# Loading the expert weights of a mixture-of-experts block in one go early on, instead of in four portions along the attention part

## The chip, the cores and the metric

The kernel runs on one core of a Trainium2 chip. The metric is the device time of one execution in microseconds; for the kernel before it is 467.49 us, the median of three runs (466.89 to 467.91). The profile is of one execution.

## What is computed

One transformer block on four sequences ("batches" below) of 512 tokens with 256 features: a modulated layer norm, retention attention with 16 heads, an output projection, and then a layer of eight experts of which each token uses two.

```python
mod = (_silu(L0_c) @ L0_wmod).reshape(L0_c.shape[0], 6, 1, -1)
sa, ca, ga, sb, cb, gb = (mod[:, 0], mod[:, 1], mod[:, 2], mod[:, 3], mod[:, 4], mod[:, 5])
...
h = _layernorm(x, axis=-1) * (1 + ca) + sa
x = x + ga * _L0_attn_ref(h, ...)          # q, k, v, gate, decayed scores, group norm, wo
h = _layernorm(x, axis=-1) * (1 + cb) + sb
x = x + gb * _L0_ffn_ref(h, ...)
...
# the expert layer
top_k_weights, top_k_indices = jax.lax.top_k(gate_logits, TOP_K)      # 2 of 8 experts
h0 = jnp.einsum('bsd,edm->bsem', x, w0_kernel)      # w0, w1: 8 x 256 x 512
h1 = jnp.einsum('bsd,edm->bsem', x, w1_kernel)
inter = jax.nn.silu(h0) * h1
out = jnp.einsum('bse,bsem,emd->bsd', combine, inter, wo_kernel)      # wo: 8 x 512 x 256
```

The weights of one expert are three matrices of 512 KB, so 1.57 MB for one expert and 12.6 MB for all eight.

## The kernel before

The kernel is written engine by engine: each engine has one stream of instructions of its own, in the order in which it is written down, and they wait for each other by semaphores. There is no scheduler.

A setup computes the modulation from `c` and `wmod`. Then TensorE walks over the four batches (L1475 to L1516). For batch b it turns the normed rows (`turn_x`, L1287), projects q and k and the gate (L1294) and v (L1313), computes the states of the chunks of 64 tokens (`state_parts`, L1329), the scores (L1347), the part that comes from the states (`from_states`, L1364) and the values (L1379). Between these stand the later steps of the batch before it, p = b - 1: group norm averages (L1389, L1394), output projection (`out_rows`, L1404), turning the second norm's rows (`turn_h2`, L1414) and the router (L1422). The projections are few, large matmuls; L1329, L1347, L1364 and L1379 are some hundred small ones of 32 to 64 columns and rows for each batch. All of it is unrolled, and only the steady part of the expert phase is a loop.

GpSimd (POOL) in batch b scatters the rows of batch b - 2 to a buffer in memory, `routed`, which is sorted by expert: eight indirect DMAs (L541), after which `scatter_done` counts `h2_free` up. VectorE (DVE) does masks, norms and routing, ScalarE (ACT) activations and copies.

After the four batches the expert phase goes through 39 tiles of 128 rows each: SyncE (SP) loads a tile (L417), TensorE multiplies with the weights of the tile's expert in `we`, and GpSimd adds the results to the output in memory.

All large transfers are issued by SyncE's stream. `load_expert(e)` issues three DMAs (L363), which write the slot of expert e in the tile `we` and count `we_in` up. The first reader of these weights as experts' weights is TensorE at L1598, after the attention part of all four batches, and it waits there for all 24 of them. Two slots serve other ends before: that of expert 7 holds `wmod_s`, which the setup's matmuls read (`setup_pe` reaches 3 with the last of them), and that of expert 6 holds `modrow`, `siluT` and `gch`, the last of which is read in every batch up to the fourth (`states`, L923; then `state_ready` is 4).

SyncE's order before is: the inputs and the attention weights, the modulation rows out to memory (L378, L379) and back (`load_gsc`, L382), and then, for each batch b, a wait for TensorE's first q projection, experts 2b, a wait for the first k projection, expert 2b + 1 (in batch 3 only expert 7), and behind that, for the batch before, `fill_gb` (L394: four DMAs that fill the columns `GB` of `h2`, once `h2_free` allows it), `store_x` (L388: x to the output) and `load_gsc` for the batch after next. Expert 6 comes last, when `state_ready` is 4.

Of the kernel before, what the change touches and what calls it, by code (L numbers as in the profile page):

```python
# [30 lines left out]
B, S, D = 4, 512, 256  # L31
# [5 lines left out]
E, F = 8, 512  # L37
# [18 lines left out]
def front_items():  # L56

    per_batch = [("hT0", "act"), ("hT1", "act"), ("q0", "act"), ("q1", "act"), ("k0", "act"), ("k1", "act"),
                 ("v01", "dve"), ("kd01", "dve"), ("kd23", "dve"), ("v23", "dve"), ("g0", "act"), ("g1", "act")]
    per_batch += [(f"s{u}{j}", "dve") for u in range(SETS) for j in range(PAIRS)]  # L60
    return [(b, n, w) for b in range(B) for n, w in per_batch]
# [52 lines left out]
def adaln_block(nc, x, wq, bq, wk, bk, wv, bv, wg, bg, wo, bo, gn_w, gn_b, gamma,  # L114
                gate_k, w0, w1, wo_e, c, wmod, out):
    ctx = ExitStack()
    with ctx:
# [6 lines left out]
        def sem(name):  # L124
            return ctx.enter_context(nc.semaphore(name))
# [120 lines left out]
        front = Ring(front_items(), ps[2:6], sem("front_full"), {"act": sem("front_act"), "dve": sem("front_dve")})  # L246
# [3 lines left out]
        def sems(names):  # L250
            return [sem(n) for n in names.split()]
# [7 lines left out]
        tanh_c, silu_ready, setup_pe, modT_ready, modrow_ready, bgh_ready, setup_done, par_ready = sems(  # L259
            "tanh_c silu_ready setup_pe modT_ready modrow_ready bgh_ready setup_done par_ready")  # L260
        gb_out, gsc_out, tmpl_out, tmpl_zero = sems("gb_out gsc_out tmpl_out tmpl_zero")
# [6 lines left out]
        x2_out, x2_last, var2, rstd2, h2n_ready, h2m_ready, h2_ready, row_ready = sems(  # L268
            "x2_out x2_last var2 rstd2 h2n_ready h2m_ready h2_ready row_ready")
# [39 lines left out]
        def table(i):  # L309
            return tabi[0] if early(i) else tabi[1]  # L310
# [28 lines left out]
        def wait(eng, pair):  # L339
            if pair is not None:  # L340
                eng.wait_ge(pair[0], pair[1])
# [14 lines left out]
        @block.sync  # L356
        def _(sp):
            def load_x(b):
                sp.dma_start(xs[:, b * NC:(b + 1) * NC, :], x_v[b]).then_inc(x_in[b], 16)

            def load_expert(e):
                for o, w, k, n in we_v:
                    sp.dma_start(we[:, e, o:o + k * n].rearrange("p (k n) -> p k n", k=k),  # L363
                                 w[e].rearrange("(k p) n -> p k n", p=P)).then_inc(we_in, 16)

            sp.dma_start(c_s, c).then_inc(c_in, 16)
            load_x(0)
            sp.dma_start(wmod_s, wmod_v).then_inc(wmod_in, 16)
            for s, d in ((wq_s, wq), (wk_s, wk), (wv_s, wv), (wg_s, wg)):
                sp.dma_start(s[:, :, :], wk_v(d)).then_inc(w_in, 16)  # L370
            for b in range(1, B):
                load_x(b)
            sp.dma_start(wo_s[:, :, :], wk_v(wo)).then_inc(wo_in, 16)
            sp.dma_start(gate_s[:, :, :], wk_v(gate_k)).then_inc(wo_in, 16)

            sp.wait_ge(modrow_ready, 1)
            for m in range(3):
                sp.dma_start(gsc_dram[:, m * D:(m + 1) * D], modrow[32 * m:32 * m + B, :]).then_inc(gsc_out, 16)  # L378
            sp.dma_start(gb_dram, modrow[96:96 + B, :]).then_inc(gb_out, 16)  # L379
            sp.wait_ge(gsc_out, 16 * 3)  # L380
            def load_gsc(b):
                sp.dma_start(gsc[:, b % 2, :], gsc_dram[b].partition_broadcast(P)).then_inc(gsc_in[b % 2], 16)  # L382

            load_gsc(0)
            load_gsc(1)
            def store_x(b, done_sem):
                wait(sp, tail.drains(b, "wo23"))
                sp.dma_start(out_v[b], xs[:, b * NC:(b + 1) * NC, :]).then_inc(done_sem, 16)  # L388

            def fill_gb(b):  # L390

                sp.wait_ge(h2_free, b + 1)
                for t in range(NC):
                    sp.dma_start(h2[:, t, GB:ROW], gb_dram[b].partition_broadcast(P)).then_inc(gb_rows, 16)  # L394


            for b in range(B):
                p = b - 1
                sp.wait_ge(front.full, front.filled(b, "q0"))
                if b < B - 1:  # L400
                    load_expert(2 * b)
                sp.wait_ge(front.full, front.filled(b, "k0"))
                if b == B - 1:
                    sp.wait_ge(gb_out, 16)
                load_expert(2 * b + 1)
                if p >= 0:
                    fill_gb(p)
                    store_x(p, x2_out)
                    if p + 2 < B:
                        sp.wait_ge(h2_ready, p + 1)  # L410
                        load_gsc(p + 2)

            def load_rows(i, s):

                r = sp.value_load(table(i)[0:1, 0, bass.ds(i, 1)], min_val=0, max_val=PAD_ROW)
                sp.wait_ge(row_used, i + 1)
                sp.dma_start(rows[s % 2], routed[bass.ds(r, P), :]).then_inc(row_in[s % 2], 16)  # L417


            sp.wait_ge(state_ready, B)  # L420
            load_expert(E - 2)
            sp.wait_ge(tab_ready, 2)
            sp.wait_ge(h2_free, B - 1)
            for i in range(EARLY):
                load_rows(i, i)
                if i == 1:
                    fill_gb(B - 1)
                if i == 2:
                    store_x(B - 1, x2_last)
                if i == 7:  # L430

                    sp.wait_ge(tmpl_ready, 1)
                    sp.dma_start(routed[PAD_ROW:PAD_ROW + P, :], tmpl).then_inc(tmpl_out, 16)
                    sp.wait_ge(pad_ready, 1)
                    for e in range(E):
                        r = sp.value_load(padi[0:1, e:e + 1], min_val=0, max_val=PAD_ROW - P)
                        sp.dma_start(routed[bass.ds(r, P), :], tmpl).then_inc(pad_out, 16)
            sp.wait_ge(tab_ready, 4)
            sp.wait_ge(tmpl_out, 16)
            sp.wait_ge(pad_out, 16 * E)  # L440
            sp.wait_ge(scattered, 16 * TOPK * NC * B)
            loads = (N_TILES - EARLY) // 4
            with sp.Fori(0, loads) as j:
                for s in range(EARLY, EARLY + 4):
                    load_rows(4 * j + s, s)
            for i in range(EARLY + 4 * loads, N_TILES):
                load_rows(i, i)
            sp.wait_ge(x2_last, 16)
            sp.wait_ge(x2_out, 16 * (B - 1))
            sp.wait_ge(gb_out, 16)  # L450
            sp.wait_ge(added, 16 * N_TILES)
# [1190 lines left out]
```

## Time and profile before

| | |
|---|---|
| median of three runs | 467.49 us (466.89 to 467.91) |
| the profiled execution's own time | 467.91 us |
| its span in the profile | 466.2 us |
| TensorE's matmuls busy | 383.2 us, 82% of the span |
| weight loads of TensorE (beside the matmuls) | 285.6 us, 61% |
| VectorE busy | 268.2 us, 58% |
| GpSimd busy | 229.5 us, 49% |
| ScalarE busy | 159.3 us, 34% |
| moved by DMA | 50.62 MB, 109 GB/s over the span |

The attention part of the four batches takes the first 204 us, the expert phase the rest. "Idle before, releaser" in a row is the time for which an engine stood still just before that group, and what ended it; "issue" there means that the profile shows nothing that the engine waited for. Rows of SPq are DMAs that SyncE issues, and their time is the time to issue them, not to move the data. The granted clock is given as a share of 2.4 GHz, so 0.50 is TensorE's lower level of 1.2 GHz.

### The profile page before, as it was taken

Reading aid. Unit: us, or ns where it says so; the run is one execution under the profiler, and the core shown is the slowest. Engines: PE = TensorE matmul, PEld = TensorE weight load, DVE = VectorE, ACT = ScalarE, POOL = GpSimd, SP = SyncE. Lnnn points to the kernel's source line nnn. Section 1 sums busy time; section 2 is a strip of 40 time slices with the busy share of each in tenths; the row PEclk is TensorE's granted clock in tenths of the full one; section 3 lists DMA queues with packets and bytes.
Section 4 is the critical chain, followed back from the end, with each engine's and each line's share of the span. In section 5 each row is a group of like instructions: output and inputs, shape, how many; then the busy total and the mean of one; then the engine's idle time right before and its main releaser. Section 6 shows DMA issues by size and latency. Waiting matters only on the chain.

```text
span 466.2 us, 11412 instructions
## 1 busy us (share of the span) xinstructions
PE 383.2 (82%) x3872; PEld 285.6 (61%) x3873; DVE 268.2 (58%) x734; ACT 159.3 (34%) x242; POOL 229.5 (49%) x163
## 2 busy tenths in 40 slices
PE   2498699579949985669099986999999999999990
PEld 2355557474649454655066553888888888788870
DVE  4267427554664555654075653577777777777750
ACT  3143162215211621102002112555565555655530
POOL 3033022704581362607051663477777777777752
PEclk9998779768965996558789997999999999999997
DMA  7754054105740178114613784243333343334321
GB/s 240 213 199 144 4 188 175 36 5 200 255 103 28 63 256 185 44 50 160 130 53 68 213 248 104 38 93 77 68 68 70 83 86 68 68 74 90 52 23 23
DMA packets 34814, 50.62 MB, mean 109 GB/s; under 512 B 4932, under 2 KB 21720, under 8 KB 34776
## 3 DMA queue, kind: packets, MB, share of 16 engines
q1 hardware_dynamic: 24536, 36.17, 26.4%
q0 software_dynamic: 8176, 13.65, 13.1%
q10 hardware_dynamic: 2064, 0.28, 0.5%
q8 instruction: 26, 0.43, 0.4%
q14 instruction: 12, 0.10, 0.1%
HBM read 31.93 MB, written 18.16 MB: 107 GB/s over the span
## 4 chain that ended last, share of the span: by engine, by line
PE 63%; DMA 11%; issue 11%; POOL 5%; DVE 3%; ACT 2%; ACTq 1%; SPq 1%; POOLq 0%; DVEq 0%
PE ps L1560 12%; PE ps L1294 9%; PE ps L1541 6%; PE ps L1540 6%; PE ps L1544 6%; DMA out_dram<-wg_s,qd 4%; PE ps L1313 3%; PE ps L1531 3%; PE ps L1552 3%; PE ps L1347 3%; DMA gcol<-in_attn_gamma_dram 3%; PE ps L1404 2%; PE ps L1379 2%; DMA rowbuf<-routed 2%; POOL routed L541 2%
## 5 line engine op out<-in xcount | busy, mean ns | idle before, releaser
L577 POOL TENSOR_TENSOR w_lo<-we,w_hi 128x1024 fp32r<-128x1024 f32 x30 | 74.9, 2496 | 28.3 <-ACT w_hi L733 25.9
L1560 PE MATMUL ps<-we,qeo 128*128 x312 | 76.6, 389 | 1.3 <-ACT qeo L718 0.8
L1560 PEld LDWEIGHTS ps<-we,qeo 128*128 128x128 f32 x312 | 58.5, 193 | 20.3 <-issue 13.1
L718 ACT COPY qeo<-ps 128x512 f32<-128x512 f32 x39 | 22.9, 588 | 130.9 <-PE ps L1552 123.3
L587 POOL DMA_INDIRECT out_dram<-wg_s,qd x30 | 46.9, 1564 | 29.9 <-DMA out_dram<-wg_s,qd 11.5
L495 POOL TENSOR_TENSOR qd<-parts,qdec 128x512 f32<-128x512 f32 x8 | 9.5, 1188 | 71.6 <-ACT parts L652 71.6
L1204 DVE TENSOR_TENSOR w_halves<-we,w_halves 128x1024 fp32r<-128x1024 f32 x30 | 36.8, 1225 | 7.5 <-ACT w_halves L733 7.4
L1531 PE MATMUL ps<-we,xn 128*128 x72 | 39.2, 672 | 2.2 <-DVE xn L1174 2.2
L541 POOL DMA_INDIRECT routed<-h,idx x32 | 32.2, 1007 | 11.5 <-issue 8.8
L1176 DVE CAST rT_halves<-ps 128x256 fp32r<-128x256 f32 x30 | 12.7, 424 | 38.7 <-PE ps L1526 38.7
L733 ACT CAST w_hi<-we 128x1024 fp32r x30 | 31.6, 1052 | 0.0
L733 ACT CAST w_halves<-we 128x1024 fp32r x30 | 31.4, 1047 | 0.0
L1184 DVE SCALAR_TENSOR_TENSOR sm<-sm,ps 128x512 f32<-128x512 f32 x39 | 26.4, 678 | 6.4 <-ACT sm L723 5.9
L1526 PE MATMUL ps<-ident,rowbuf 128*128 128x128 f32 x78 | 15.8, 286 | 16.9 <-DMA rowbuf<-routed 16.9
L1540 PE MATMUL ps<-w_halves,rT_halves 128*128 128x512 f32 x60 | 29.2, 487 | 0.0
L929 DVE TENSOR_TENSOR sm<-ps,dmask 128x512 f32<-128x512 f32 x32 | 19.8, 680 | 16.0 <-PE ps L1347 16.0
L1294 PE MATMUL ps<-hT,wq_s 128*128 128x512 f32 x32 | 21.0, 797 | 8.6 <-ACT hT L643 8.6
L1191 DVE TENSOR_TENSOR sm<-sm,ps 128x512 f32<-128x512 f32 x39 | 26.6, 681 | 2.2 <-PE ps L1531 1.6
L1540 PE MATMUL ps<-w_hi,rT_halves 128*128 128x512 f32 x60 | 26.2, 436 | 0.0
L1541 PE MATMUL ps<-w_hi,rT_halves 128*128 128x512 f32 x60 | 23.7, 395 | 0.0
L723 ACT ACTIVATE sm<-ps 128x512 f32<-128x512 f32 x39 | 23.6, 605 | 0.3 <-PE ps L1531 0.3
L1541 PE MATMUL ps<-w_halves,rT_halves 128*128 128x512 f32 x60 | 23.6, 394 | 0.0
(210 smaller groups left out, 740.3 us busy)
## 6 DMA issues: line engine op xcount, KB each, us to landing
rowbuf<-routed SPq DMA_DIRECT2D x39, 260.5 KB, 2.9
we<-in_ffn_w_kernel_dram SPq DMA_DIRECT2D x16, 512.0 KB
we<-in_ffn_wo_kernel_dram SPq DMA_DIRECT2D x8, 512.0 KB
routed<-z SPq DMA_DIRECT2D x9, 260.5 KB, 3.7
xs<-in_attn_x_dram SPq DMA_DIRECT2D x4, 512.0 KB, 14.2
h<-gb_dram SPq DMA_DIRECT2D x16, 128.0 KB, 6.5
out_dram<-xs SPq DMA_DIRECT2D x4, 512.0 KB, 8.4
we<-in_wmod_dram SPq DMA_DIRECT2D x1, 1536.0 KB, 7.3
```

The costliest lines, as they stand in the source:

```text
L541: g.indirect_dma_start(routed, bass.IndirectOffsetOnAxis(ap=idx[:, k, t:t + 1], axis=0), h2[:, t, :], None).then_inc(scattered, 16)
L577: g.tensor_tensor(w_lo[1], expert_up(e, 1), w_hi[1].bitcast(F32), ALU.subtract)\
L587: g.indirect_dma_start(out, bass.IndirectOffsetOnAxis(ap=meta[s % 4][:, TOK - D:TOK - D + 1].bitcast(I32), axis=0), ey[s % 2], None, compu ...
L733: a.copy(w_hi[which], expert_up(e, which)).then_inc(w_hi_ready[which], 1)
L1191: v.tensor_tensor(ein[s % 2], eth[s % 2], up_ps[s % 2][1][:, :], ALU.mult).then_inc(in_done, 1)
L1204: v.tensor_tensor(w_lo[0], expert_up(e, 0), w_hi[0].bitcast(F32), ALU.subtract)\
L1294: last = mm(front.bank(b, n)[:, :], s[:, k, ft * P:(ft + 1) * P], hT[:, k, :], start=k == 0, stop=k == FT - 1)
L1531: last = mm(up_ps[s % 2][which][:, :], rT[s % 2][:, k, :], weights(e, (which * FT + k) * F, F), start=k == 0, stop=k == FT - 1)
L1540: mm(dst, rT_hi[s % 2][:, k, :], w_hi[which][:, k * F:(k + 1) * F], start=k == 0, stop=False)
L1541: mm(dst, rT_lo[s % 2][:, k, :], w_hi[which][:, k * F:(k + 1) * F], start=False, stop=False)
L1544: last = mm(dst, rT_hi[s % 2][:, k, :], w_lo[which][:, k * F:(k + 1) * F], start=False, stop=k == FT - 1)
L1560: last = mm(down_ps, eit[s % 2][:, k, :], weights(e, 2 * FT * F + k * D, D), start=k == 0, stop=k == KF - 1)
```

## The change

Only SyncE's stream changes. Directly behind the first two `load_gsc`, experts 0 to 5 are issued with no wait between them, then, after a wait for the setup's matmuls and for the store of `gb`, expert 7. The waits for the q and k projections of each batch are gone, and the loop over batches keeps `fill_gb`, `store_x` and `load_gsc` alone. Expert 6 stays where it is. The numbers of transfers and of bytes are the same.

```diff
             load_gsc(0)
             load_gsc(1)
+            for e in range(E - 2):
+                load_expert(e)
+
+            sp.wait_ge(setup_pe, 3)
+            sp.wait_ge(gb_out, 16)
+            load_expert(E - 1)
+
...
-            for b in range(B):
-                p = b - 1
-                sp.wait_ge(front.full, front.filled(b, "q0"))
-                if b < B - 1:
-                    load_expert(2 * b)
-                sp.wait_ge(front.full, front.filled(b, "k0"))
-                if b == B - 1:
-                    sp.wait_ge(gb_out, 16)
-                load_expert(2 * b + 1)
-                if p >= 0:
-                    fill_gb(p)
-                    store_x(p, x2_out)
-                    if p + 2 < B:
-                        sp.wait_ge(h2_ready, p + 1)
-                        load_gsc(p + 2)
+            for b in range(B - 1):
+                fill_gb(b)
+                store_x(b, x2_out)
+                if b + 2 < B:
+                    sp.wait_ge(h2_ready, b + 1)
+                    load_gsc(b + 2)
```

SyncE's stream in the first batch, before (each row is a DMA with its target, source and shape; `front_full` counts TensorE's finished projections):

```order
L382 DMA gsc<-gsc_dram 128x768
L363 DMA we<-in_ffn_w_kernel_dram 128x2x512 [waits front_full]
L363 DMA we<-in_ffn_w_kernel_dram 128x2x512
L363 DMA we<-in_ffn_wo_kernel_dram 128x4x256
L363 DMA we<-in_ffn_w_kernel_dram 128x2x512 [waits front_full]
L363 DMA we<-in_ffn_w_kernel_dram 128x2x512
L363 DMA we<-in_ffn_wo_kernel_dram 128x4x256
L363 DMA we<-in_ffn_w_kernel_dram 128x2x512 [waits front_full]
```

and the same place of the changed kernel:

```order
L382 DMA gsc<-gsc_dram 128x768
L363 DMA we<-in_ffn_w_kernel_dram 128x2x512 x2
L363 DMA we<-in_ffn_wo_kernel_dram 128x4x256
L363 DMA we<-in_ffn_w_kernel_dram 128x2x512 x2
L363 DMA we<-in_ffn_wo_kernel_dram 128x4x256
L363 DMA we<-in_ffn_w_kernel_dram 128x2x512 x2
L363 DMA we<-in_ffn_wo_kernel_dram 128x4x256
```

The third expert, which waited for batch 1, now follows the second with nothing between them, and so do the next three.

SyncE's stream from the middle of batch 2 to the last expert, before:

```order
L382 DMA gsc<-gsc_dram 128x768 [waits h2_ready]
L363 DMA we<-in_ffn_w_kernel_dram 128x2x512 [waits gb_out,front_full]
L363 DMA we<-in_ffn_w_kernel_dram 128x2x512
L363 DMA we<-in_ffn_wo_kernel_dram 128x4x256
L394 DMA h<-gb_dram 128x256 [waits h2_free]
L394 DMA h<-gb_dram 128x256 x3
L388 DMA out_dram<-xs 128x4x256 [waits tail_dve]
L363 DMA we<-in_ffn_w_kernel_dram 128x2x512 [waits state_ready]
L363 DMA we<-in_ffn_w_kernel_dram 128x2x512
```

and of the changed kernel:

```order
L382 DMA gsc<-gsc_dram 128x768 [waits h2_ready]
L401 DMA h<-gb_dram 128x256 [waits h2_free]
L401 DMA h<-gb_dram 128x256 x3
L395 DMA out_dram<-xs 128x4x256 [waits tail_dve]
L363 DMA we<-in_ffn_w_kernel_dram 128x2x512 [waits state_ready]
L363 DMA we<-in_ffn_w_kernel_dram 128x2x512
```

Expert 7 has left the place between `load_gsc` and `fill_gb`; `fill_gb`, `store_x` and expert 6 keep their order and their waits.

## Rows read from the trace of the kernel before

**Rows 1.** The page: instruction transfers in the table of DMA queues
```profile
q8 instruction: 26, 0.43, 0.4%
```

**Rows 2.** Chain that ended last, batch 0: start us, us, what
```profile
41.06 1.15 issue
...
48.78 1.27 issue
50.05 1.47 PE ps L1379 x87
51.52 2.27 issue
...
58.18 3.78 PE ps L1294 x4
```

**Rows 3.** Stretches: length, busy of PE, PEld, DVE, ACT, POOL, PEclk, DMA share, GB/s
```profile
42.21:50.05 7.84, 6.21 (x255) 5.19 (x254) 7.13 (x12) 2.08 (x4) 0.51 (x1) 0.78 0.02 4
50.06:53.78 3.72, 1.46 (x128) 1.30 (x128) 0.44 (x1) 0.00 (x0) 0.00 (x0) 0.90 0.02 4
```

**Rows 4.** A stretch of one microsecond in batch 0, same columns
```profile
43.00:44.00 1.00, 0.66 (x26) 0.29 (x16) 1.00 (x3) 0.25 (x1) 0.00 (x0) 0.50 0.06 16
```

**Rows 5.** Chain that ended last, batches 2 and 3
```profile
133.52 4.24 issue
...
138.98 1.90 PE ps L1414 x8
...
177.47 4.10 issue
```

**Rows 6.** Stretches that hold 256 TensorE instructions and end with those stalls
```profile
129.16:137.75 8.59, 3.21 (x127) 2.76 (x128) 6.93 (x17) 2.08 (x4) 6.89 (x4) 0.64 0.49 117
175.25:181.56 6.31, 1.86 (x139) 1.53 (x130) 2.62 (x10) 0.92 (x2) 1.35 (x2) 0.82 0.70 77
```

**Rows 7.** SyncE's DMA issues in order of time: start us, us, line, what
```profile
27.73 0.94 SPq L363 DMA_DIRECT2D we<-in_ffn_w_kernel_dram  x2
...
61.99 0.88 SPq L363 DMA_DIRECT2D we<-in_ffn_w_kernel_dram  x2
...
74.42 0.39 SPq L388 DMA_DIRECT2D out_dram<-xs  x1
...
127.19 1.78 SPq L394 DMA_DIRECT2D h<-gb_dram  x4
...
174.11 1.77 SPq L394 DMA_DIRECT2D h<-gb_dram  x4
...
178.19 0.93 SPq L363 DMA_DIRECT2D we<-in_ffn_w_kernel_dram  x2
```

**Rows 8.** Stretches around the loads of experts 0 and 1
```profile
28.00:32.00 4.00, 4.00 (x12) 2.04 (x11) 0.80 (x9) 3.38 (x6) 2.61 (x3) 1.00 0.87 281
32.00:36.00 4.00, 4.00 (x24) 3.38 (x23) 2.21 (x5) 0.10 (x1) 0.98 (x1) 1.00 1.05 387
36.00:40.00 4.00, 4.00 (x118) 2.04 (x117) 2.36 (x11) 2.09 (x4) 1.50 (x2) 1.00 0.90 312
```

**Rows 9.** The stretch of 256 TensorE instructions that ends with the stall at 41.06
```profile
39.07:42.20 3.13, 1.63 (x129) 1.33 (x129) 1.83 (x5) 1.27 (x2) 2.99 (x3) 1.00 0.14 43
```

**Rows 10.** GpSimd's instructions in order of time, batch 2
```profile
114.32 1.21 POOL L541 DMA_INDIRECT routed<-h,idx  x1 [0.18 <-issue]
115.83 1.42 POOL L541 DMA_INDIRECT routed<-h,idx  x1 [0.30 <-issue]
117.56 0.96 POOL L541 DMA_INDIRECT routed<-h,idx  x1 [0.30 <-issue]
...
127.74 1.27 POOL L522 TENSOR_TENSOR wob<-wo_s,gsc 128x512 f32<-128x512 f32 x1 [2.89 <-DMA routed<-h,idx]
...
134.88 3.28 POOL L514 TENSOR_TENSOR h<-h,gsc 128x1024 f32<-128x1024 f32 x1
```

**Rows 11.** The same view, batch 3
```profile
174.29 1.27 POOL L522 TENSOR_TENSOR wob<-wo_s,gsc 128x512 f32<-128x512 f32 x1 [2.35 <-DMA routed<-h,idx]
```

## The prediction

> **What bounds the kernel now.** I read the profile in this order: the chain that ended last, to see what the attention part waits for; TensorE's stretches, to see what its unexplained pauses have in common; then SyncE's issues beside the DMA share, to see which transfers lie under them. The change touches only when transfers run, so the question is who shares the DMA engines with them.
>
> In batch 0 the chain is TensorE alone, and it is broken by pauses called "issue", of 1.15, 1.27 and 2.27 us, in the midst of runs of equal small matmuls [rows 2]. No semaphore stands there: the loops of L1347 and L1379 wait only before their first instruction. What they have in common is their distance. From the end of the first to the end of the second TensorE ran 255 matmuls and 254 weight loads, which with three instructions of its sequencer is 512, two times 256; from there to the end of the third it is 128 + 128 = 256 [rows 3]. The page shows 26 transfers of instructions with 0.43 MB, 16.5 KB each [rows 1], and a microsecond of batch 0 in which nothing else is moved shows exactly one of them: 16 GB/s over 1 us is 16 KB, at 0.06 of 16 engines, so one DMA engine for one microsecond [rows 4]. So TensorE's program comes in blocks of 256 instructions, each by one transfer, and where the instructions are small TensorE is through with a block before the next one is there. The next block is fetched only after the one before it was begun: the stretch from one block's start to the next takes 3.7 us for 1.5 us of matmuls, and the two stretches before it 7.84 us [rows 3]. From 39 to 54 us this, and not arithmetic, sets the pace of batch 0, and nothing else runs that could take its place: batch 1's first projection, at 58.18, stands behind it on TensorE [rows 2].
>
> Two pauses are longer: 4.24 us in batch 2 and 4.10 us in batch 3 [rows 5]. The 256 instructions before each of them, to its end, took 8.6 and 6.3 us [rows 6], where the same number took 3.7 us in batch 0. What differs is the DMA share of the stretch: 0.49 and 0.70 instead of 0.02. In batch 2 it is `fill_gb` (issued from 127.19) and the store behind it; in batch 3 these two from 174.11 and expert 6 from 178.19 [rows 7]. So I read: a block of instructions that is fetched while SyncE's queue is full comes 2.6 us (6.3 - 3.7) to 4.9 us (8.6 - 3.7) later than one on idle DMA engines.
>
> **The change, step by step.** (1) Issue and stream. Before, experts 0 and 1 were issued from 27.73, when their waits were already fulfilled, and expert 2 only at 61.99 [rows 7]. So experts 0 and 1 stay where they are, and 2, 3, 4, 5 and 7, five times 1.57 = 7.9 MB, now follow them at once. The stream of 0 and 1 with the two `gsc` loads (0.79 MB) was 281, 387 and 312 GB/s over three stretches of 4 us, 3.9 MB, with the DMA engines at 0.87 to 1.05 of their time [rows 8]. At 330 to 350 GB/s seven experts need 32 us, from about 30 to about 62 us. Where the DMA share was 0.02 from 42 to 54 us it will be full.
>
> (2) Cost in batch 0. Four block changes lie between 39 and 54 us, and each sets the path. The first begins at 39.07 and ends at 42.20 [rows 9]. It was fetched when expert 1's last transfers still ran, and yet took 3.1 us; but those ended at about 40, and now they don't end. Its cost lies between 0 and 2.6 us; I take the middle, 1.3 us. The other three (two within the 7.84 us to 50.05, one to 53.79) ran on idle DMA engines and now run in the full stream. No row shows a block fetched in a steady stream of expert weights and nothing else. The bounds are 0, from [rows 9], and 4.9 us, from the stretch in batch 2. I take 2.6 us each, since the stretch in batch 3 is the one with an expert's load in it and the highest share. That makes 3 x 2.6 = 7.8 us. Stretched so, the starts of the blocks come at about 43.5, 50, 56.5 and 63 us, so the last fetch still falls within the stream, just. Nothing hides it: no other engine's result is what TensorE lacks there. The granted clock in these stretches is 0.78 and 0.90 of 2.4 GHz; longer pauses will lower it, but the matmuls of a block need less than the block's wait, and the first projections of batch 1 came after a pause before too.
>
> (3) The fifth block after these begins beyond 68 us in batch 1, whose large projections take several microseconds for few instructions; a fetch that comes 3 us late has cover there. If that cover were gone it would cost another 2.6 us.
>
> (4) Gains in batches 1 to 3. The streams of experts 2 and 3 (62 to 73 us), 4 and 5, and 7 disappear. Nobody on the chain waited for one of them, and TensorE wants the experts only after 204 us. What they touched is GpSimd's scatter in batch 2: the descriptor work of one indirect DMA took 1.42 us under experts 4 and 5 against 0.96 us of the others, and the last landing was waited for 2.89 us, against 2.35 us in batch 3 [rows 10, 11]. Together with a first one of 1.21 us, that is 0.25 + 0.46 + 0.54 = 1.25 us at most by which `h2_free`, and `fill_gb` behind it, could come earlier in batch 2. `fill_gb` is what the block's fetch in 129 to 138 us collides with, so the pause of 4.24 us may end earlier. But right behind it, at 138.98, L1414 needs h2 of GpSimd's L514, which ends at 134.88 + 3.28 = 138.16 [rows 5, 10]: no more than 0.8 us can be won there. In batch 3 the scatter's last wait is already the short one, and I allow 0.3 us. I take -0.5 us for all of this, between 0 and -1.1. The pause of 4.10 us in batch 3 stays, since `fill_gb`, the store and expert 6 keep their waits.
>
> (5) At nothing: SyncE's own order. `fill_gb` of batch 0 now lands behind expert 7, at about 65 us; the scatter that needs it is in batch 2, after 114 us. The removed waits save SyncE time it doesn't need. The two added waits are for things done by 27 us. If the queue makes SyncE wait with issuing, only `fill_gb` and the store of batch 0 are behind it, and the latter isn't due before 74 us.
>
> **Sum.** 467.91 + 1.3 + 7.8 - 0.5 = 476.5 us for an execution like the profiled one. That one was 0.42 us over the median of its runs, so I say 476.1, rounded 476 us.
>
> The Trainium skill's page "Runtime: NRT & Kernel Launch", section "Instruction fetch mechanics", says the same of the blocks, 16 KiB and 256 instructions fetched while the page before runs, but of the cost that it is "one DMA tail-bump, mostly hidden". This trace doesn't agree in its small matmuls, where 1.15 to 4.24 us are left open at single crossings. By that rule the change would cost nothing in batch 0, which is rival A below.
>
> **Rivals.** (A) The fetch isn't slowed by a stream of large reads; what slowed it in batches 2 and 3 was `fill_gb`, which reads one row of memory for 128 partitions and moves only 77 to 117 GB/s. For it: [rows 9], 3.1 us at the end of expert 1's stream; against it: expert 6 is in the 6.3 us of [rows 6]. Then step (2) is 0, step (4) between 0 and -0.8, and the time 466.7 to 467.5 us, for the most part no difference that a measurement shows. The skill's page "DMA: Bandwidth & Descriptors", section "Queues, rings and completion order", has each DMA engine take turns between its queues packet by packet; by that, a single instruction transfer waits for one packet of the stream and not for the stream, which is this rival, and the 8.6 us of batch 2 don't look like it.
>
> (B) The fetch is slowed as in batch 2, by 4.9 us: 4 x 4.9 = 19.6 us, less 0.5, on 467.5: 486.6 us. For it: a queue that is full all the time, where in batch 3 it filled only in part. Against it: in batch 2 the DMA engines moved 117 GB/s at 0.49 share, so the single descriptor was slow; in the expert stream they move three times as much in the same time, and whatever stands ahead of the fetch goes by faster.
>
> (C) Faster: as in (A), and the scatters end earlier by the full amount of step (4), 1.1 us: 467.5 - 1.1 = 466.4 us, perhaps 0.5 less if L514 itself runs quicker. Its place is GpSimd's L541 in batches 2 and 3. It decides only if the blocks of batch 0 come less than 0.05 us late each, since four of them have 1.1 - 0.94 us to share before the gain can no longer be told; that the cap of 0.8 us would have to be reached in full speaks against it.
>
> **How the numbers follow.** A measurement of this kernel can tell about 0.2% from no change, 0.94 us. The forecast, fetches in the stream late by 1 to 3.5 us each: 0.63, with 470 to 481 us of its own. (B) and what lies between: 0.14, 481 to 488 us. (A): 0.15. (C): 0.08. So slower 0.77, same 0.15, faster 0.08. The range takes in (A) and most of (B): 466.8 to 486.6 us.
>
> **What would show it.** In the changed kernel's profile TensorE's pauses at 41, 49 and 52 us should be longer by some 1.3 to 2.6 us each, with a fourth one between the first two, still at multiples of 256 instructions, the DMA share from 42 to 60 us near 1.0, batch 1's first projection at about 67 us instead of 58.2, and from there on everything the same distance apart as before, within 1 us. Steps (4) and (5) show in GpSimd's L541 of batch 2 at 0.96 us each and the pause of batch 2 at 3.5 to 4.3 us. Wrong it would be if the pauses of batch 0 kept their lengths while the DMA share is full (A), or if batch 1 or 2 lost or won more than 1.5 us by themselves: then another engine's instructions or data depend on the stream, which I have not seen.

## The result and the profile after

The changed kernel takes 481.25 us (median of four runs, 478.86 to 482.39) against 467.7 us (median of four of the kernel before), a ratio of 1.028 with a 95% interval of 1.022 to 1.033. It is 13.5 us slower; 8.5 us were forecast. The profiled execution took 477.89 us, less than any of these four, with a span of 476.2 us, 10.0 us more than before. Here and below a ratio and its interval compare only the fast runs of two kernels (those within 1.5% of a kernel's fastest), while a median is of all runs, so the two can differ; the profiles of front_two, no_fill and calm are of executions above that line.

The chain that ended last, batch 0 of the changed kernel (lines are four lower here: L1360 is L1364, L1375 is L1379, L1290 is L1294):

```profile
40.33 1.68 issue
...
45.64 2.79 issue
48.42 0.71 PE ps L1360 x32
...
52.52 2.40 issue
54.91 2.04 PE ps L1375 x127
56.96 4.43 issue
...
65.78 3.78 PE ps L1290 x4
```

It answers to [rows 2]: four pauses in place of three, 11.3 us together where 4.7 us were. Batch 1's first projection comes at 65.78 instead of 58.18. The stretches from the end of one pause to the end of the next (columns as in [rows 3]):

```profile
42.02:48.42 6.40, 3.62 (x128) 3.05 (x127) 4.64 (x8) 2.08 (x4) 0.00 (x0) 0.73 1.07 374
48.42:54.91 6.49, 4.09 (x127) 3.45 (x127) 2.49 (x4) 0.00 (x0) 0.00 (x0) 0.56 1.07 371
54.91:61.39 6.48, 2.04 (x128) 1.80 (x128) 0.00 (x0) 0.00 (x0) 0.00 (x0) 0.50 0.94 318
```

Each holds one block of 256 instructions, with one or two lost or of the sequencer, and each takes 6.4 to 6.5 us whether its matmuls take 2.0 or 4.1 us. DMA moves 374, 371 and 318 GB/s meanwhile, where it moved 4 in [rows 3].

The traces also hold the instruction transfers themselves (queue q8, 16 KB each), and they say where in a block the time went. In the kernel before, the blocks begun at 42.21, 46.15, 50.05 and 53.79 us have their transfer start 1.0 to 1.6 us later (at 43.76, 47.35, 51.09 and 55.09 us). In the changed kernel those begun at 42.02, 48.42 and 54.91 us have theirs 3.8 to 4.1 us later (45.92, 52.47 and 58.67 us). The transfer itself takes 0.9 to 1.3 us before and 1.1 us after, and each pause ends 1.2 to 1.7 us behind the transfer's end, in both kernels. So the stream doesn't slow the transfer of a block; it delays its start. Queues, packets, MB and share of the 16 engines, in the changed kernel from 42.02 to 45.90 us (no instruction transfer) and from 45.90 to 46.00 us, and in the kernel before from 51.05 to 51.15 us:

```profile
q1 hardware_dynamic: 961, 1.46, 106.6%
...
q8 instruction: 1, 0.02, 70.6%
...
q8 instruction: 1, 0.02, 80.9%
```

SyncE's issues, and the end of the stream:

```profile
26.69 0.94 SPq L363 DMA_DIRECT2D we<-in_ffn_w_kernel_dram  x2
...
50.85 1.87 SPq L363 DMA_DIRECT2D we<-in_ffn_wo_kernel_dram  x1
52.77 3.27 SPq L401 DMA_DIRECT2D h<-gb_dram  x4
81.42 0.39 SPq L395 DMA_DIRECT2D out_dram<-xs  x1
```

```profile
56.00:60.00 4.00, 0.96 (x70) 0.72 (x54) 0.00 (x0) 0.00 (x0) 0.00 (x0) 0.50 1.05 360
60.00:64.00 4.00, 2.61 (x102) 2.44 (x103) 0.88 (x3) 0.00 (x0) 0.00 (x0) 0.50 0.37 98
```

The stream with the fill behind it ends at about 61 us.

### The profile page after: what moved, and what is told of

Its sections match the earlier page's. It is cut to its first block, busy times and chain, and to the rows that moved or that the text cites. A ratio compares the mean times of both kernels' runs of the same rounds, so it can differ in the third digit from the quotient of the medians.

```text
span 476.2 us, 11412 instructions
## 1 busy us (share of the span) xinstructions
PE 382.7 (80%) x3872; PEld 285.0 (60%) x3873; DVE 270.0 (57%) x734; ACT 159.4 (33%) x242; POOL 230.0 (48%) x163
## 3 DMA queue, kind: packets, MB, share of 16 engines
q0 software_dynamic: 8176, 13.65, 13.1%
## 4 chain that ended last, share of the span: by engine, by line
PE 58%; DMA 13%; issue 12%; POOL 8%; DVE 3%; ACT 2%; ACTq 1%; SPq 1%; POOLq 0%; DVEq 0%
PE ps L1556 12%; PE ps L1290 8%; PE ps L1537 6%; PE ps L1536 6%; PE ps L1540 5%; DMA out_dram<-wg_s,qd 5%; POOL routed L537 3%; PE ps L1527 3%; PE ps L1548 3%; PE ps L1375 2%; PE ps L1343 2%; DMA routed<-h,idx 2%; DMA gcol<-in_attn_gamma_dram 2%; PE ps L1309 2%; DMA rowbuf<-routed 2%
## 5 line engine op out<-in xcount | busy, mean ns | idle before, releaser
L537 POOL DMA_INDIRECT routed<-h,idx x32 | 32.2, 1006 | 11.5 <-issue 9.1
L1536 PE MATMUL ps<-w_halves,rT_halves 128*128 128x512 f32 x60 | 29.3, 488 | 0.0
L1290 PE MATMUL ps<-hT,wq_s 128*128 128x512 f32 x32 | 22.1, 836 | 7.6 <-ACT hT L639 7.6
L1343 PE MATMUL ps<-qeo,kT 32*64 32x128 f32 x512 | 16.8, 348 | 9.0 <-issue 7.5
```

Of the source, the lines that this page charges most:

```text
L537: g.indirect_dma_start(routed, bass.IndirectOffsetOnAxis(ap=idx[:, k, t:t + 1], axis=0), h2[:, t, :], None).then_inc(scattered, 16)
L1290: last = mm(front.bank(b, n)[:, :], s[:, k, ft * P:(ft + 1) * P], hT[:, k, :], start=k == 0, stop=k == FT - 1)
L1536: mm(dst, rT_hi[s % 2][:, k, :], w_hi[which][:, k * F:(k + 1) * F], start=k == 0, stop=False)
```

## Experiments

The runs are from several chips, and those of one comparison from one chip. I call "batch b" the time from TensorE's first q projection of a batch to that of the next (for batch 3, to the first expert matmul). Single runs of one kernel spread by up to 3.5% on one chip, so where the medians are close, the lengths of the batches in the profiles say more.

| profile | batch 0 | batch 1 | batch 2 | batch 3 | median of the runs, us |
|---|---|---|---|---|---|
| kernel before, first profile | 35.4 | 46.3 | 49.1 | 56.4 | 467.7 |
| before_again | 34.0 | 43.1 | 51.3 | 59.0 | 466.49 |
| before_third | 34.6 | 42.6 | 49.3 | 57.9 | 466.83 |
| changed kernel, first profile | 44.0 | 45.2 | 51.1 | 57.7 | 481.25 |
| after_again | 45.2 | 45.1 | 51.0 | 59.0 | 479.37 |
| late_stream | 33.6 | 43.3 | 50.9 | 58.9 | 462.76 (before: 462.1) |
| front_one | 36.9 | 42.7 | 47.3 | 57.1 | 461.7 (462.1) |
| front_two | 38.7 | 43.2 | 51.3 | 59.1 | 467.75 (462.1) |
| no_fill | 33.5 | 45.6 | 51.2 | 55.4 | 460.62 (462.1) |
| before_less | 32.1 | 44.9 | 51.1 | 58.5 | one run |
| after_less | 39.5 | 45.8 | 46.7 | 59.4 | one run |
| calm | 34.4 | 45.3 | 51.0 | 54.8 | 458.61 (466.83) |
| calm_again | 34.2 | 45.5 | 49.4 | 53.0 | 462.15 (466.28) |
| calm_front | 44.1 | 47.3 | 51.0 | 55.2 | 475.23 (466.28) |

**The same stream, later.** Kernel late_stream is the changed kernel with

```diff
-            for e in range(E - 2):
+            for e in range(2):
+                load_expert(e)
+            sp.wait_ge(pv_done, SETS)
+            for e in range(2, E - 2):
                 load_expert(e)
```

> The changed kernel with one wait more in SyncE's stream: experts 0 and 1 go out as before, and experts 2 to 5 and 7 in one piece too, but only when the last values of batch 0 are multiplied (TensorE done with L1375 of batch 0). The stream then lies under batch 1's projections, some 56 to 80 us. My theory (the stream costs time only because it holds up TensorE's blocks of instructions while the small matmuls of batch 0 run): the pauses of batch 0 are back at 1.2, 1.3 and 2.3 us, none at 46 us, and the time is that of the kernel before within 1 us, 467 to 469 us. Rival (a stream of 7.9 MB in one piece costs time wherever it lies, through memory, SBUF or the queue behind it): 474 us or more, as the changed kernel.

Batch 0 is 33.6 us, no longer than in any profile of the kernel before, and no pause stands at 46 or 57 us, though the same 7.9 MB still run in one piece. The median is 0.7 us above that of the kernel before on this chip; the ratio of 1.011 (1.002 to 1.020) makes it some 5 us. Either is well below 13.5 us, but the forecast of no more than 1 us isn't shown. The profile says where the stream went. Batch 1's small matmuls now meet its end and the fill behind it, and one block takes 8.6 us, its transfer starting 6.1 us after the block's begin:

```profile
78.67 5.10 issue
```
```profile
75.16:83.77 8.61, 2.38 (x153) 1.95 (x139) 7.54 (x21) 2.78 (x6) 5.41 (x3) 0.87 0.60 180
```

Batch 1 is hardly longer for it (43.3 us against 43.1 and 42.6), as TensorE waits for GpSimd at that place anyway: turning the second norm's rows begins 30.8 us into batch 1, against 29.3 us in before_again, and the 1.4 us are made up behind it, which no run explains. So the stream costs by what it lies over. I hadn't foreseen the second meeting.

**Doses.** Kernels front_one and front_two are the kernel before with expert 2, or 2 and 3, taken out of the loop and issued behind expert 1. This is front_one's edit; front_two has `range(2, 4)`:

```diff
             load_gsc(1)
+            early_experts = range(2, 3)
+            for e in (0, 1, *early_experts):
+                load_expert(e)
...
-                if b < B - 1:
+                if b < B - 1 and b and 2 * b not in early_experts:
                     load_expert(2 * b)
...
-                load_expert(2 * b + 1)
+                if b and 2 * b + 1 not in early_experts:
+                    load_expert(2 * b + 1)
```

> The kernel before with expert 2 alone moved to the front: issued right behind experts 0 and 1, the others where they were. The stream ends about 4.5 us later, at about 45 us. My theory: the block begun at about 42 us is fetched in the stream and comes 2.7 us late, the first one up to 1 us, the later ones as before; a pause of 2 to 3 us near 46 us, 470.5 to 471.5 us. Rival (the cost goes with the megabytes moved ahead, a fifth of the change's 13.5 us): the same 470 us, so this run tells only together with front_two. Rival (the stream has to be long): 467.5 us.

> The same with experts 2 and 3 at the front; the stream ends at about 49 to 50 us. My theory, with a cost for each block that is fetched in the stream: the blocks begun at 42 and at 48.5 us both come late, the pauses near 46 and 52.5 us are as in the changed kernel (2.8 and 2.4 us), the one before 61 us is back at about 2.3 us; 472.5 to 474 us. Rival (cost by megabytes, two fifths of 13.5): 473 us too, but then the last pause would be lengthened as well.

Against 33.5 and 33.6 us on the same chip (no_fill and late_stream, whose batch 0 is that of the kernel before), batch 0 is 3.3 us longer with one expert and 5.2 us with two, where 3 to 4 and 5 to 6.5 us were expected of the whole time. The chain of front_two, batch 0:

```profile
40.42 2.03 issue
...
46.18 2.60 issue
...
54.79 1.54 issue
```
```profile
42.00:46.00 4.00, 3.55 (x128) 3.21 (x127) 2.98 (x6) 2.08 (x4) 0.07 (x1) 0.57 1.07 374
46.00:50.00 4.00, 1.40 (x59) 1.14 (x52) 1.77 (x3) 0.00 (x0) 0.00 (x0) 0.91 0.30 94
```

The pause at 46 us is as in the changed kernel, the one at 52.5 us is missing and the last one is short, since the stream was over at about 47 us, earlier than I had reckoned. The instruction transfers agree: the block begun at 42.45 us has its transfer start 3.9 us later, the next ones 1.1 to 1.2 us later. In front_one the pause at 46 us is 0.54 us and not 2 to 3 us: its stream ended at about 43 us, just when that block was asked for, and every transfer from then on starts 0.7 to 1.5 us after its block's begin. The expected total came out, but not at the expected place. Against late_stream its first block is 1.7 us longer (3.67 us against 1.93), of which 1.1 us are made up in the next, where the matmuls otherwise wait for the states; 1.2 us are lost in the third block and 1.1 us behind the fourth, with the granted clock at 0.50 from 46 to 50 us and at 0.70 from 56 to 60 us (0.82 from 46 to 50 us in late_stream). What does show the cost by blocks is front_two: its second block pays in full, its third not at all. In the time of the whole kernel front_one's 461.7 us is no difference (ratio 1.004, 0.999 to 1.009), where 3 to 4 us more were expected, and front_two's 467.75 us (1.011, 1.003 to 1.019) fits; front_one's batch 2 happened to be 2 to 4 us shorter than the others'.

**The changed kernel again, beside the kernel before.**

> The kernel before, unchanged, for a profile on the same chip as the next three. Batch 0 (TensorE's first projection of batch 0 to the first of batch 1) took 35.4 us in its first profile; expected here 33.5 to 35.5 us, with pauses of 1 to 2.5 us at multiples of 256 instructions.

> The changed kernel, unchanged, on this chip, with more runs of both. What is open: its profile says 10 us more than that of the kernel before, its runs 13.5 us more. Expected: batch 0 longer by 8.5 to 10 us than in the kernel before (four blocks late by 1.3 to 2.8 us each), and the median of the runs 9 to 13 us above. If the difference lay in the chip's clock in those few runs, the difference of many runs comes nearer to 9; if the change also loses 3 to 4 us behind batch 0, batches 1 to 3 together are that much longer in this profile.

479.37 us against 466.49 us: 12.9 us, ratio 1.029 (1.023 to 1.035). In the two profiles batch 0 is longer by 11.3 us and batch 1 by 2.1 us; batches 2 and 3 are equal to 0.4 us. The two profiled executions themselves are 16.6 us apart (462.12 and 478.75 us), and 3.9 us of it lie in the expert phase (251.0 and 254.9 us), which the change doesn't touch; over all the profiles of this case that phase takes 250.9 to 256.4 us. The chain of before_again, batch 0:

```profile
42.37 1.91 issue
44.28 3.03 PE ps L1364 x112
...
51.83 0.89 issue
52.71 1.17 PE ps L1379 x70
...
56.01 1.98 PE ps L1294 x4
```

and of after_again:

```profile
41.00 2.15 issue
...
46.60 2.87 issue
...
54.01 2.07 issue
...
58.11 4.44 issue
62.55 1.62 PE ps L1375 x92
...
66.94 3.78 PE ps L1290 x4
```

In the kernel before only the pause of 0.89 us is one between blocks; that of 1.91 us stands ahead of L1364's first matmul, where the code waits for the states, and not at a multiple of 256. Its first profile had 1.15, 1.27 and 2.27 us [rows 2]. And batch 1's first four projection matmuls take 3.78 us instead of 1.98. The last two blocks of before_again and then two stretches of it, and below them after_again, tell why:

```profile
46.14:49.38 3.24, 3.24 (x137) 2.90 (x132) 2.23 (x4) 0.21 (x1) 0.00 (x0) 0.71 0.02 5
49.38:52.71 3.33, 1.71 (x159) 1.39 (x137) 1.94 (x4) 0.00 (x0) 0.00 (x0) 1.00 0.02 5
...
52.00:56.00 4.00, 2.20 (x105) 1.87 (x105) 1.71 (x6) 1.45 (x2) 0.00 (x0) 1.00 0.02 4
56.00:60.00 4.00, 3.99 (x13) 2.08 (x14) 0.48 (x3) 1.97 (x4) 1.21 (x1) 1.00 0.19 70
```
```profile
56.00:60.00 4.00, 2.04 (x128) 1.80 (x128) 0.00 (x0) 0.00 (x0) 0.00 (x0) 0.50 1.08 370
64.00:68.00 4.00, 3.13 (x22) 2.12 (x11) 1.70 (x6) 1.55 (x2) 0.00 (x0) 0.50 0.01 4
68.00:72.00 4.00, 4.00 (x9) 1.97 (x8) 0.48 (x3) 1.24 (x2) 0.48 (x1) 0.61 0.00 0
```

After four long pauses the granted clock is 0.50, the 1.2 GHz level, until 68 us and beyond; before it was at 1.00 when the projections began. That is 1.8 us in these four matmuls (3.78 - 1.98) and about 1 us in the last small ones and the turning before them: 62.55 to 66.94 is 4.4 us, 52.71 to 56.01 3.3 us. Block by block the second pair reads 4.13 us against 1.81, 6.32 against 4.74, 6.60 against 3.24 and 6.48 against 3.33, then these 4.4 against 3.3; together 11.5 us, less 0.2 us by which the first of them begins earlier.

The lower clock isn't the stream's alone. The first profile of the kernel before, calm and calm_again, all without the stream in batch 0, also take 3.78 us for those four matmuls; before_again, before_third, late_stream and no_fill take 1.98 us. The kernel with the whole stream takes 3.54 to 3.78 us in each of its four profiles. So the stream makes the slow case the rule, and 1.8 us is what that costs where the kernel before had the fast one.

**One block less.** In before_less and after_less half of the value matmuls of batch 0 are left out, one block of instructions, so batch 0's attention comes out wrong; each has one profile:

```diff
-                for t in range(2):
+                for t in range(2 if b else 1):
```

> The kernel before without half of the value matmuls of batch 0 (128 matmuls with 128 weight loads, one block of instructions; batch 0's attention is then wrong). Theory (blocks set the pace): batch 0 is shorter by one crossing, 3.5 to 3.8 us, though the matmuls left out are only 1.5 us of work. Rival (the small matmuls themselves or their data set the pace): shorter by 1.5 us.

> The changed kernel with the same part left out. Theory (each block fetched in the stream costs 2.6 us more): batch 0 shorter by 6 to 6.6 us than in the changed kernel, so the change costs 6 us in batch 0 here and not 8.6. Rival (the stream costs by its bytes or its length, whatever TensorE runs): shorter by 1.5 to 3.8 us, and the change still costs 8.6 us in batch 0.

The changed kernel's batch 0 falls from 45.2 to 39.5 us, 5.7 us for 1.5 us of matmuls (6 to 6.6 expected), and its fourth pause is gone:

```profile
41.70 2.10 issue
46.91 3.49 issue
54.93 2.07 issue
```

The kernel before's falls from 34.0 to 32.1 us, 1.9 us, where I expected 3.5 to 3.8. That is nearer to the 1.5 us of the other theory. In before_again blocks don't set the pace alone: from 48.84 to 51.33 us its chain is VectorE's masking of the scores (L929), and the last two blocks took 3.24 and 3.33 us, not the 3.7 us of [rows 3]. With a block less TensorE waits longer for that masking, 1.36 us in place of 0.73. With one block less the change costs 7.4 us in batch 0 instead of 11.3. A cost that went with the bytes or the length of the stream would have stayed near 11.3.

**What holds up batches 2 and 3.** Kernel no_fill leaves out the fills of batches 1 and 2, so that a part of the expert output is scaled wrongly, and GpSimd's wait for them:

```diff
-                for t in range(NC):
+                for t in range(NC if b in (0, B - 1) else 0):
                     sp.dma_start(h2[:, t, GB:ROW], gb_dram[b].partition_broadcast(P)).then_inc(gb_rows, 16)
...
-                    settle(pool, [(idx_ready, b + 1), (row_ready, b + 1), (gb_rows, 16 * NC * (b + 1))], pool_passed)
+                    settle(pool, [(idx_ready, b + 1), (row_ready, b + 1), (gb_rows, 16 * NC * (1 + (b == B - 1)))], pool_passed)
```

> The kernel before without the four DMAs that fill the columns GB of h2 for batches 1 and 2 (these rows then keep the values of batch 0, so a part of the expert output is scaled wrongly); the stores and the expert loads stay. It tells what lengthens the pauses of 4.24 and 4.10 us in batches 2 and 3. If it is fill_gb, as rival A of the prediction had it: both fall to 1 to 1.5 us, and the time falls by 2 to 4 us, since the chain goes through the second. If any traffic on SyncE's queue does it (my theory): the one in batch 2 falls to 1.5 to 3 us, since the store remains, the one in batch 3 to 2 to 3.5 us, since store and expert 6 remain; 465 to 467 us.

The pause in batch 3 is 1.53 us, where before_again has 5.69 us and before_third 5.83 us:

```profile
177.77 1.53 issue
```
```profile
175.99 5.69 issue
```

The block that ends with this pause, in before_again and in no_fill, with the same matmuls in both:

```profile
173.70:181.68 7.98, 1.93 (x142) 1.61 (x140) 2.73 (x11) 0.98 (x2) 1.04 (x2) 0.75 0.73 127
175.48:179.30 3.82, 1.92 (x142) 1.60 (x140) 2.79 (x11) 0.98 (x2) 1.15 (x2) 1.00 0.33 106
```

Its transfer starts 5.5 us after the block's begin in before_again and 1.5 us after it in no_fill. This is the first rival's value and not mine: it is the fill that lengthens this pause. The store runs in no_fill too. Expert 6 doesn't enter: it is issued at 178.48 us there, after the transfer had started at 176.94 us, and in before_again, where it is issued at 176.72 us, DMA moves 79 GB/s up to the transfer at 179.16 us and reaches 372 GB/s only from 181 us, so its weights still stood behind the fill. Batch 3 is 55.4 us instead of 57.9 and 59.0. The median is 1.5 us lower than the kernel before's, less than a comparison on this chip can tell (ratio 1.001, 0.995 to 1.007).

**A version without that meeting.** In kernel calm the kernel before keeps its expert loads; the fill and the store of batch 1 wait for the values of batch 2, and those of batch 2 stand behind expert 6:

```diff
-                if p >= 0:
-                    fill_gb(p)
-                    store_x(p, x2_out)
-                    if p + 2 < B:
-                        sp.wait_ge(h2_ready, p + 1)
-                        load_gsc(p + 2)
+                if p == 0:
+                    fill_gb(0)
+                    store_x(0, x2_out)
+                if 0 <= p and p + 2 < B:
+                    sp.wait_ge(h2_ready, p + 1)
+                    load_gsc(p + 2)
+                if p == 1:
+                    sp.wait_ge(pv_done, SETS * b + SETS)
+                    fill_gb(1)
+                    store_x(1, x2_out)
...
             load_expert(E - 2)
+            fill_gb(B - 2)
+            store_x(B - 2, x2_out)
```

> A version meant to beat both: the kernel before with its expert loads where they are, but without other traffic of SyncE in front of the small matmuls of batches 2 and 3. fill_gb and the store of batch 1 wait until the values of batch 2 are done (pv_done 6), and those of batch 2 are issued behind expert 6. Theory: the block begun at about 129 us and the one begun at about 175 us are fetched on idle DMA engines; the pauses of 4.24 and 4.10 us fall to 0 to 1.5 us. In batch 2 L514 caps the gain at 0.8 us, in batch 3 the chain goes through the pause, so 2.5 to 3 us; together 3 to 4 us faster, ratio 0.992. Against it: the fill of batch 1 now lands just before the scatter that needs it, and if it comes late GpSimd waits and the gain is gone.

> The version with fill_gb and the stores of batches 1 and 2 moved behind the small matmuls, once more. Its first comparison gave 0.982 [0.974, 0.989], 8 us, while the profiles show only the 3 to 4 us that I expected, in batch 3 (54.8 us against 57.9 and 59.0). If the 3 to 4 us are all there is: 0.990 to 0.994. If the 8 us are real: 0.978 to 0.986, and something outside batch 3 must be shorter in the profile too.

It is faster than the kernel before both times, by 1.8% (0.982, 0.974 to 0.989) and by 1.2% (0.988, 0.983 to 0.993); 0.8% had been expected. In the profiles the pause in batch 3 is 1.05 and 1.08 us:

```profile
175.04 1.08 issue
```

Batch 3 is 54.8 and 53.0 us against 57.9, 59.0 and, in the first profile, 56.4: 2 to 6 us. In batch 2 nothing was won (51.0 and 49.4 us against 49.1 to 51.3); in calm's profile the chain there runs through GpSimd's wait for the scatter's landing, not through TensorE's pause. The second ratio lies between the two that had been set against each other, 0.990 to 0.994 and 0.978 to 0.986. What either comparison has beyond batch 3 isn't found.

The same moves in the changed kernel:

> The same moves of fill_gb and the stores, made in the changed kernel, so with experts 2 to 5 and 7 in one stream at the front. Theory (two separate costs, blocks late in batch 0 by the stream and in batch 3 by fill_gb): batch 0 as in the changed kernel, 44 to 45.5 us, with four pauses of 2 to 4.4 us; batch 3 about 55 us with a pause of about 1 us; the time 11 to 13.5 us above the version without the stream, 475 us here. Rival (the two costs overlap, the stream's gain of calm in later batches was hidden by fill_gb): less than 9 us above it.

475.23 us, 13.1 us above calm_again in the same comparison. Batch 0 is 44.1 us, 9.9 us longer, with four pauses:

```profile
40.07 2.10 issue
...
45.73 2.77 issue
...
53.01 2.07 issue
...
57.11 4.44 issue
```

The two costs are separate: taking away the one in batch 3 leaves the stream's whole price.

## Why the prediction was right, and where its size was off

The direction, the place and the mechanism were as forecast, and 481.25 us lies within the range of 466.8 to 486.6 us. But it lies at the lower edge of the part given to rival (B), for reasons that aren't (B)'s.

- Step (1), the stream: as forecast, a little faster. 360 to 373 GB/s and the DMA share over 1.0 from 40 to 60 us, the end at about 61 us.
- Step (2), blocks: the three stretches are 6.40, 6.49 and 6.48 us, forecast 6.3 (3.7 + 2.6). They begin at 42.0, 48.4, 54.9 and end at 61.4 us, forecast 43.5, 50, 56.5 and 63. But the 2.6 us were the right number by luck. I took them from the stretch in batch 3 as the one with an expert's load in it, and no expert's weights moved in it before the transfer had started: it was long because of the fill. The same block took 8.0 and 8.1 us in before_again and before_third, and from these the sum would have had 4.3 us or more for each, which is nearly rival (B). The first block, put at 1.3 us, took 3.7 us instead of 3.1 in the first pair of profiles and 4.1 instead of 1.8 us in the second.
- In the first pair batch 0 grew by 8.6 us, where the terms of step (2) made 9.1. What was mis-sized is what the blocks are compared with. I took 3.7 to 3.9 us for a block on idle engines from one profile, whose batch 0 of 35.4 us was the longest of three of this kernel (34.0 and 34.6). In before_again the last two blocks took 3.24 and 3.33 us, and the chain of batch 0 isn't TensorE alone, as it was in [rows 2]. Batch 0 grew by 11.3 us in that pair.
- Step (2) also said that the lower clock would cost nothing, since the first projections "came after a pause before too". In [rows 2] they did, at 3.78 us for four matmuls; in before_again and before_third they take 1.98 us. Against these that is 1.8 us more behind the pauses, and about 1 us within the 11.3. The sentence held for the one profile that I had, and for calm and calm_again, but not for every execution of the kernel.
- Step (3): as forecast. The block begun at 61.39 us brings no pause, the next one is at 105.98 us.
- Step (4) failed. The first two indirect DMAs of GpSimd take 1.21 and 1.42 us in the changed kernel too, with no expert load near, and the last landing is waited for longer, 4.34 us instead of the 2.89 of [rows 10]:

```profile
120.78 1.21 POOL L537 DMA_INDIRECT routed<-h,idx  x1 [0.18 <-issue]
122.29 1.42 POOL L537 DMA_INDIRECT routed<-h,idx  x1 [0.30 <-issue]
...
135.63 1.26 POOL L518 TENSOR_TENSOR wob<-wo_s,gsc 128x512 f32<-128x512 f32 x1 [4.34 <-DMA routed<-h,idx]
```

 In before_again the same wait is 4.73 us with the loads of experts 4 and 5. So those loads were not what slowed the scatter, and its 0.5 us of gain is nothing. The pause of 4.24 us in batch 2, which I made the collision to watch, isn't on the chain of the changed kernel, of before_again or of before_third: TensorE there waits for GpSimd's h2 instead, 5.5 us in the changed kernel and 7.5 us in before_again. It is on the chain again in after_less, with 4.38 us, so it comes and goes from one execution to the next.
- Step (5): as forecast; the fill is issued at 52.77 us, the store at 81.42, and nobody waits for either.
- "From there on the same distance within 1 us" was too narrow. Batches 2 and 3 were 2.0 and 1.3 us longer in the first pair; the second pair, equal to 0.4 us, shows that this is spread and not the change.

The sum of the batches in the second pair is 11.3 + 2.1 - 0.3 + 0 = 13.1 us, against 12.9 us between the medians on that chip. That is in part luck: in the first pair the same sum is 8.6 - 1.1 + 2.0 + 1.3 = 10.8 us, against 13.5. So 8.6 to 11.3 us lie in batch 0 and are shown; what makes up the rest of the 13 us is open beyond the lower clock at batch 1's first projections.

Of the rivals, (A) is half right: in batch 3 the fill alone lengthens the pause. But its conclusion, that a stream of large reads does not, is refuted by front_two, the changed kernel and after_less. (B)'s 4.9 us for a block occurs nowhere in batch 0, where it is 3.4 us at most; late_stream's block of 8.6 us comes near it, under the stream's end and the fill. (C) has no ground left, as the scatter gains nothing.

## What to carry to other kernels

A long unrolled run of small matmuls needs its instructions as much as its data, and they come through the same DMA engines: put bulk loads under the few large matmuls, not under the many small ones. When transfers are moved out of phases where nobody waited for them, ask first what the phase they are moved into reads from memory, instructions included. And take the baseline of a stretch that is paced by such fetches from two or three profiles, since one can be 1.4 us off in 35.

## What the runs showed of the hardware that I had not expected

A small slow transfer holds up instructions more than a large fast one. Under 370 GB/s of expert weights a block in batch 0 takes 6.3 to 6.6 us from start to start, and its transfer starts 3.8 to 4.1 us after the block's begin. Under the fill, which reads one row of memory for 128 partitions and moves some 77 GB/s [rows 6], the block in batch 3 took 6.4 us in the first profile and 7.4 to 8.2 us in the nine others that keep the fill there, with the transfer's start after 4.2 and 4.8 to 5.9 us. Without the fill, with the store left, the block took 3.8 us, and with fill and store moved away 3.3 and 3.4 us. The Trainium skill's page "DMA: Bandwidth & Descriptors", section "Queues, rings and completion order", has a DMA engine take turns between its queues packet by packet. The traces agree with this in kind: a packet of SyncE's queue took 66 ns on average in the stream (1.5 KB each) and 114 to 134 ns in the fill (0.9 KB each), and the wait ahead of the transfer is the longer one there. No run here shows how many packets stand ahead.

The clock can add to the price of such pauses: the granted clock went from 0.73 over 0.56 to 0.50 in the three stretches shown of the changed kernel, and the first four projection matmuls behind them took 3.78 us, where they take 1.98 us at 1.00 (before_again).
